# A fused attention and feed-forward block: order of the first and last items, x1 staged in pairs, two weight loads on another queue

### What is the reference?

```python
def attn(x, W_qkv, temp, W_out, b_out):
    w = (x @ W_qkv.T).reshape(B, N, h, d).transpose(0, 2, 1, 3)
    norm = jnp.sqrt(jnp.sum(w * w, axis=-2, keepdims=True))
    w_normed = w / jnp.maximum(norm, 1e-12)
    logits = jnp.sum(w_normed * w_normed, axis=-1) * temp[None, :, :]
    Pi = jax.nn.softmax(logits, axis=1)
    Pi_n = Pi / (jnp.sum(Pi, axis=-1, keepdims=True) + 1e-08)
    dots = jnp.einsum('bhn,bhnd->bhd', Pi_n, w * w)[:, :, None, :]
    out = -(w * Pi[..., None]) / (1.0 + dots)
    return out.transpose(0, 2, 1, 3).reshape(B, N, D) @ W_out.T + b_out

def ffn(x, weight, disha):
    pooled = x.reshape(*x.shape[:-1], 256 // 64, 64).sum(axis=-2)
    return jnp.einsum('bsd,od->bso', x, weight) + pooled @ disha

x = x + attn(layernorm(x), W_qkv, temp, W_out, b_out)
x = x + ffn(layernorm(x), weight, disha)
```

### What does the change do?

Four things are edited. SyncE, not ScalarE, issues the loads of the query weight and of disha, behind the first half of x. In step 2, VectorE makes the first `x1t_lo` of item 0 before `u_ch` of item 1, and ScalarE normalises the second half of item 2 earlier. For item 14, the layer norm's rstd is made in halves, TensorE runs the first feed-forward product before it spreads Pi of item 15, and VectorE makes `x1t_lo` earlier and the statistics between the short hops. For item 15, all of x1 is staged in four pairs of tiles, alternately through `spread` and `stage`, between the output projections.

```diff
--- before.py
+++ after.py
@@ -287,6 +287,8 @@
                     if isinstance(b, int) and b == 0:
 
                         sp.dma_start(x_tok[:, 0, 0:HT], x_dram[0, :, 0:HT]).then_inc(first_loaded, 16)
+                        sp.dma_start(raw_q[:], w_qkv.rearrange("(c p) d -> p c d", p=P)).then_inc(q_loaded, 16)
+                        sp.dma_start(raw_d[:], disha).then_inc(d_loaded, 16)
                         sp.dma_start(x_tok[:, 0, HT:TILES], x_dram[0, :, HT:TILES]).then_inc(x_loaded[0], 16)
                     else:
                         if isinstance(b, int) and b in (2, 3):
@@ -401,19 +403,21 @@
             def step(i, s):
 
                 sums = there(i - 2) and not last(i - 2)
-                if last(i - 2):
-
-                    q = s % 2
-                    pool.wait_ge(last_stats_half, 1)
-                    half_rstd(0, q, ln2_stats, ln2, last_chain, last_rstd_half, slice(0, HT))
-                    pool.wait_ge(stats2_ready, B)
-                    half_rstd(1, q, ln2_stats, ln2, last_chain, rstd2_ready, slice(HT, TILES))
+                if i - 2 >= B - 2:
+
+                    b, q, n = i - 2, s % 2, i - B
+                    pool.wait_ge(last_stats_half, n + 1)
+                    half_rstd(2 * n, q, ln2_stats, ln2, last_chain, last_rstd_half, slice(0, HT))
+                    if last(i - 1):
+                        split_u(i - 1, 0)
+                    pool.wait_ge(stats2_ready, b + 1)
+                    half_rstd(2 * n + 1, q, ln2_stats, ln2, last_chain, rstd2_ready, slice(HT, TILES))
                 elif there(i - 2):
 
                     b, q = i - 2, s % 2
                     reach(pool, stats2_ready, b + 1)
                     half_rstd(b, q, ln2_stats, ln2, ln2_chain, rstd2_ready)
-                if there(i - 1):
+                if there(i - 1) and not last(i - 1):
                     split_u(i - 1, 0)
                 if sums:
                     result(i - 2, s % 2, 0)
@@ -463,9 +467,6 @@
 
         @block.scalar
         def _(act):
-            act.dma_start(raw_q[:], w_qkv.rearrange("(c p) d -> p c d", p=P)).then_inc(q_loaded, 16)
-            act.dma_start(raw_d[:], disha).then_inc(d_loaded, 16)
-
             act.wait_ge(const_chain, 4)
             nc.scalar.activation(table_probe[:], ones[:, 0:1], ACT.Copy)
             act.wait_ge(q_loaded, 16)
@@ -510,7 +511,12 @@
 
             def save_z(b, q, k):
 
-                if k == 0:
+                if b == B - 2:
+                    if k == 0:
+                        act.wait_ge(last_rstd_half, 1)
+                    elif k == PAIRS // 2:
+                        act.wait_ge(rstd2_ready, b + 1)
+                elif k == 0:
                     reach(act, rstd2_ready, b + 1)
                 reach(act, out_ready, PAIRS * b + k + 1)
                 reach(act, z_done, PAIRS * b + k + 1)
@@ -601,10 +607,10 @@
             u_high_part(0, 1, 0)
             save_rows(1)
             u_high_part(0, 1, 1)
+            normalise(2, 0, 2, 1)
             exponents(1)
             pi_high(1)
             staged_hi(xt_staged, 5, half(xt_hi, 0), xt_hi_ready)
-            normalise(2, 0, 2, 1)
             save_pi_rows(1)
             own_rowsums(1)
             staged_hi(xt_staged, 6, half(xt_hi, 1), xt_hi_ready)
@@ -618,6 +624,11 @@
                     staged_hi(x1t_staged, 2 * (i - 2) + 1, half(x1t_hi, 0), x1t_hi_ready)
                     save_w(i, s % 2, 1)
                     save_w(i, s % 2, 2)
+                elif last(i - 2):
+                    for k in range(PAIRS):
+                        cols = slice(2 * k * P, (2 * k + 2) * P)
+                        staged_hi(x1t_pair_staged, k + 1, x1t_hi[:, :, cols], x1t_pair_hi,
+                                  (stage[:] if k % 2 else spread_halves)[:, :, 0:2 * P])
                 else:
                     staged_hi(x1t_staged, 2 * (i - 2) + 1, half(x1t_hi, 0), x1t_hi_ready)
                     if there(i):
@@ -625,12 +636,7 @@
                         save_w(i, s % 2, 1)
                 if last(i - 1):
                     u_high(i - 1, 0)
-                if last(i - 2):
-                    for k in range(PAIRS // 2, PAIRS):
-                        cols = slice(2 * k * P, (2 * k + 2) * P)
-                        staged_hi(x1t_pair_staged, k - 1, x1t_hi[:, :, cols], x1t_pair_hi,
-                                  (spread_halves if k == PAIRS // 2 else stage[:])[:, :, 0:2 * P])
-                else:
+                if not last(i - 2):
                     staged_hi(x1t_staged, 2 * (i - 2) + 2, half(x1t_hi, 1), x1t_hi_ready)
                 if there(i) and i > 2:
                     save_w(i, s % 2, 2)
@@ -835,7 +841,7 @@
             def last_result():
 
                 b, q = B - 1, (B - 1) % 2
-                dve.wait_ge(last_rstd_half, 1)
+                dve.wait_ge(last_rstd_half, 2)
                 for k in range(PAIRS):
                     if k == PAIRS // 2:
                         dve.wait_ge(rstd2_ready, B)
@@ -867,7 +873,7 @@
                 ins = nc.vector.bn_stats(ln2_stats[:, q, t], x1[:, q, t])
                 if t == TILES - 1:
                     ins.then_inc(stats2_ready, 1)
-                elif t == HT - 1 and last(b):
+                elif t == HT - 1 and b >= B - 2:
                     ins.then_inc(last_stats_half, 1)
 
             def softmax(i, s):
@@ -1007,9 +1013,9 @@
                 for n in range(3):
                     attention_hop(i - 1, 0, n)
                     second_stats(i - 2, s % 2, HT + 1 + n)
-                attention_u(i - 1, (s - 1) % 2, 0)
                 if i == 2:
                     staged_lo(x1t_hi_ready, 1, half(x1t_lo, 0), half(x1t_hi, 0), x1t_lo_ready)
+                attention_u(i - 1, (s - 1) % 2, 0)
 
                 staged_lo(x1t_hi_ready, 2 * (i - 2) + 2, half(x1t_lo, 1), half(x1t_hi, 1), x1t_lo_ready)
 
@@ -1050,30 +1056,42 @@
             attention_hop(b, 0, 1)
             second_stats(b - 1, 1 - q, 3)
             attention_hop(b, 0, 2)
+            staged_lo(x1t_hi_ready, 2 * (b - 1) + 1, half(x1t_lo, 0), half(x1t_hi, 0), x1t_lo_ready)
+            residual(b - 1, (b - 1) % RING, 2)
             attention_u(b, q, 0)
-            residual(b - 1, (b - 1) % RING, 2)
             residual(b - 1, (b - 1) % RING, 3)
-            staged_lo(x1t_hi_ready, 2 * (b - 1) + 1, half(x1t_lo, 0), half(x1t_hi, 0), x1t_lo_ready)
-            for t in range(HT, TILES):
-                second_stats(b - 1, 1 - q, t)
             attention_sums(b, q, 1)
             attention_hop(b, 1, 0)
+            second_stats(b - 1, 1 - q, HT)
+            attention_hop(b, 1, 1)
+            second_stats(b - 1, 1 - q, HT + 1)
+            attention_hop(b, 1, 2)
+            second_stats(b - 1, 1 - q, HT + 2)
             staged_lo(x1t_hi_ready, 2 * (b - 1) + 2, half(x1t_lo, 1), half(x1t_hi, 1), x1t_lo_ready)
-            attention_hop(b, 1, 1)
-            attention_hop(b, 1, 2)
+            second_stats(b - 1, 1 - q, HT + 3)
             attention_u(b, q, 1)
             split_u_parts(b, 1)
-            for k in range(PAIRS - 1):
-                x1_pair(b, k)
-            staged_lo(x1t_hi_ready, 2 * b + 1, half(x1t_lo, 0), half(x1t_hi, 0), x1t_lo_ready)
-            residual(b, b % RING, PAIRS - 1)
-            for k in range(PAIRS // 2, PAIRS):
+
+            def x1t_low(k):
+
                 cols = slice(2 * k * P, (2 * k + 2) * P)
-                staged_lo(x1t_pair_hi, k - 1, x1t_lo[:, :, cols], x1t_hi[:, :, cols], x1t_pair_lo,
-                          (spread_halves if k == PAIRS // 2 else stage[:])[:, :, 0:2 * P])
-                if k == PAIRS // 2:
-                    for t in range(TILES - 2, TILES):
-                        second_stats(b, q, t)
+                staged_lo(x1t_pair_hi, k + 1, x1t_lo[:, :, cols], x1t_hi[:, :, cols], x1t_pair_lo,
+                          (stage[:] if k % 2 else spread_halves)[:, :, 0:2 * P])
+
+            x1_pair(b, 0)
+            residual(b, b % RING, 1)
+            x1t_low(0)
+            second_stats(b, q, 2)
+            second_stats(b, q, 3)
+            residual(b, b % RING, 2)
+            x1t_low(1)
+            residual(b, b % RING, 3)
+            second_stats(b, q, 4)
+            second_stats(b, q, 5)
+            x1t_low(2)
+            second_stats(b, q, 6)
+            second_stats(b, q, 7)
+            x1t_low(3)
             last_result()
 
         @block.tensor
@@ -1144,8 +1162,10 @@
                     pe.wait_ge(out_ready, PAIRS * (b + 1) + 1)
                 else:
                     reach(pe, z_saved, PAIRS * b + 1)
-                if k >= PAIRS // 2 and last(b):
-                    pe.wait_ge(x1t_pair_lo, k - 1)
+                if last(b):
+                    if k == 0:
+                        pe.wait_ge(x1_ready, PAIRS * b + 3)
+                    pe.wait_ge(x1t_pair_lo, k + 1)
                 elif k % 2 == 0:
                     reach(pe, x1t_lo_ready, 2 * b + k // 2 + 1)
```

(17 more changed lines are left out.)

### What did one profiled run look like?

One profiled execution on the slowest core, in us unless ns is written; L12 is line 12 of the kernel. 1 busy time (PEld: TensorE's weight loads), 2 busy tenths in 40 slices (PEclk: granted clock), 3 DMA queues, 4 the chain that ended last, 5 costly groups with the idle time before them and its releaser, 6 DMA issues.

```text
span 402.5 us, 8336 instructions
## 1 busy us (share of the span) xinstructions
PE 389.7 (97%) x3019; PEld 355.5 (88%) x3019; DVE 337.8 (84%) x831; ACT 289.7 (72%) x640; POOL 308.7 (77%) x320
## 2 busy tenths in 40 slices
PE   8898989999999999999999999999999999999896
PEld 7576879999898989989898998989899998988885
DVE  4999978988888888888888898798889887787985
ACT  2787687795968779595977869597776969584340
POOL 2596478889797888889697888969788896945391
PEclk9999999999999999999999999999999999999999
DMA  7420020504114050502305050220505020202023
GB/s 271 143 103 2 7 99 1 211 2 156 55 54 157 2 210 1 181 30 85 126 1 211 2 209 2 103 107 2 209 2 210 0 106 3 105 2 91 15 85 125
DMA packets 6536, 35.07 MB, mean 87 GB/s; under 512 B 928, under 2 KB 1888, under 8 KB 2656
## 3 DMA queue, kind: packets, MB, share of 16 engines
q1 hardware_dynamic: 6144, 34.21, 22.6%
q10 hardware_dynamic: 352, 0.33, 0.3%
HBM read 17.76 MB, written 16.78 MB: 86 GB/s over the span
## 4 chain that ended last, share of the span: by engine, by line
PE 87%; DVE 7%; issue 2%; ACT 2%; DMA 1%; POOL 1%; DVEq 0%; ACTq 0%; SPq 0%
PE acc L1133 44%; PE acc L1122 19%; PE stage L1082 13%; PE logit L1175 4%; PE spread L1201 3%; PE logit L1082 2%; DVE ln_stats L734 2%; DMA x_tok<-in_L_attn_x_dram 1%; DVE x1t_lo L678 1%; DVE w_sq L794 1%; DVE u_ch L816 1%; DVE ln_stats L867 1%; DVE xt_lo L678 1%; PE acc L1082 1%; ACT xn L549 0%
## 5 line engine op out<-in xcount | busy, mean ns | idle before, releaser
L351 POOL TENSOR_TENSOR x<-x,z_scaled 128x512 f32<-128x512 f32 x60 | 77.7, 1308 | 14.1 <-ACT z_scaled L519 14.1
L338 POOL TENSOR_TENSOR u_lo<-u_ch,u_hi 128x1024 fp32r<-128x1024 f32 x29 | 70.0, 2413 | 7.5 <-ACT u_hi L500 7.4
L343 POOL TENSOR_TENSOR x_tok<-x_tok,bias 128x2048 f32<-128x2048 f32 x16 | 73.9, 4624 | 0.0
L482 ACT ACTIVATE x1t_hi<-stage 128x1024 fp32r<-128x1024 f32 (+1 forms) x32 | 32.5, 1016 | 35.9 <-PE stage L1082 35.9
L1133 PE MATMUL acc<-wf_hi,x1t_hi 128*128 128x256 f32 x256 | 54.4, 294 | 0.5 <-DVE x1t_lo L678 0.5
L1133 PE MATMUL acc<-wo_hi,u_hi 128*128 128x256 f32 x256 | 54.0, 292 | 0.5 <-ACT z_scaled L519 0.4
L858 DVE TENSOR_TENSOR x<-x_tok,acc 128x512 f32<-128x512 f32 x64 | 42.3, 678 | 14.4 <-PE acc L1133 14.2
L369 POOL TENSOR_TENSOR ln_rstd<-ln_var,neg_half 128x8 f32<-128x8 f32 (+1 forms) x33 | 51.9, 1574 | 2.6
L1133 PE MATMUL acc<-wf_hi,x1t_lo 128*128 128x256 f32 x256 | 51.6, 283 | 0.0
L1133 PE MATMUL acc<-wo_hi,u_lo 128*128 128x256 f32 x256 | 51.5, 283 | 0.0
L1133 PE MATMUL acc<-wo_lo,u_hi 128*128 128x256 f32 x256 | 51.4, 282 | 0.0
(11 more groups left out here) (117 smaller groups left out, 908.7 us busy)
## 6 DMA issues: line engine op xcount, KB each, us to landing
x_tok<-in_L_attn_x_dram SPq DMA_DIRECT2D x15, 1024.0 KB, 5.6
out_dram<-x SPq DMA_DIRECT2D x15, 1024.0 KB, 4.2
x_tok<-in_L_attn_x_dram SPq DMA_DIRECT2D x2, 512.0 KB, 5.9
out_dram<-x SPq DMA_DIRECT2D x4, 256.0 KB, 2.5
raw_q<-in_L_attn_W_qkv_dram ACTq DMA_DIRECT2D x1, 256.0 KB, 5.4
raw_f<-in_L_ffn_weight_dram SPq DMA_DIRECT2D x1, 256.0 KB, 5.2
raw_o<-in_L_attn_W_out_dram SPq DMA_DIRECT2D x1, 256.0 KB, 5.5
bias<-in_L_attn_b_out_dram SPq DMA_DIRECT2D x1, 128.0 KB
```

The lines of the kernel that those rows point to most:

```text
L338: nc.gpsimd.tensor_tensor(u_lo[:, c], u_ch[:, c], u_hi[:, c].bitcast(F32), ALU.subtract).then_inc(u_lo_ready, 1)
L343: nc.gpsimd.tensor_tensor(x_tok[:, slot], x_tok[:, slot], bias[:].unsqueeze(1).to_broadcast([P, TILES, D]), ALU.add).then_inc(biased, 1)
L351: nc.gpsimd.tensor_tensor(x1[:, q, pair], x1[:, q, pair], z_scaled[:, pair], ALU.add).then_inc(out_ready, 1)
```

### What were the times without the change?

| | |
|---|---|
| time, median of 3 runs | 404.36 us (404.27 to 404.42) |
| the profiled execution's own time | 404.24 us |
| its span | 402.5 us |
| TensorE (PE) busy | 389.7 us, 97% of the span |
| VectorE (DVE) busy | 337.8 us, 84% |
| ScalarE (ACT) busy | 289.7 us, 72% |
| GpSimd (POOL) busy | 308.7 us, 77% |
| chain that ended last | PE 87%, DVE 7%, issue 2%, ACT 2%, DMA 1%, POOL 1% |

### What was predicted before the run?

TensorE, busy 97% of the span, was taken to bound the kernel, so only its waits could be won: 404.36 - 0.1 (start) - 1.0 (step 2) - 0.2 (end) = 403.1 us, range 402.2 to 404.1.

### Faster or slower?

About level: a run takes 0.48% less time than it did.

The kernel after takes 402.45 us (median of 6 runs, 402.10 to 402.71) against 404.39 us (404.27 to 404.61, 6 runs): a ratio of 0.9952, 95% interval 0.9941 to 0.9962, so 1.9 us faster. The profiled execution took 402.71 us, the slowest of the six, with a span of 400.9 us against 402.5 us.

A forecast was written before the change was run, and what follows sets the result against it.

The forecast's parts named there:

- The wait in step 2: TensorE idles 1.06 us before staging x1's second half; x1t_lo first removes the whole wait, 1.0 us lasting to the end.
- The end: Last two items: last projection starts 0 to 0.4 us later, staging in pairs removes a 0.51 us wait; net 0.2 us.
- The second half: Last item: staging in pairs removes TensorE's wait of 0.51 us before the last feed-forward products.
- The start: Kernel start: x up to about 1 us earlier, mostly hidden by 44 filler transposes running to 8.27; 0.1 us won.
- The strongest way to slower: Query weight after 7 us delays first projection 1 us, last u_ch 1 us later: 405.2 us; slower by over 0.2%: 0.05.

### Why the kernel is faster, and where the prediction was right and wrong

The kernel went from 404.39 to 402.45 us, and the main cause is in step 2. VectorE now makes x1t_lo of item 0 ahead of u_ch of item 1, so TensorE no longer waits for the staging buffer. That swap alone took the kernel before from 404.29 to 403.22 us (ratio 0.9969, 0.9958 to 0.9981), and the stretch around it shrank from 10.53 to 9.34 us. The second cause is the staging of the last item in pairs between its output projections: alone, with item 14's rstd in halves, 404.41 to 403.40 us (0.9970 to 0.9988), and 13.10 us in place of 13.86 us from the first output projection of the last item to the last product. By their medians alone (1.07 and 1.01 us) the two can't be ranked; by the traces they are 1.20 and 0.76 us. The new order of item 14 costs 0.25 us. By the traces these three sum to -1.20 - 0.76 + 0.25 = -1.71 us. The loads, alone -0.25 us by the medians with an interval that holds zero, could make up the rest of the measured -1.94 us, but that isn't proven.

**The forecast of 403.1 us, by 1.3 us faster.** The direction and the place of the largest gain were right. The size was 0.6 us short, and each of the three terms was too small or not settled.

**The wait in step 2, taken as 1.0 us.** The mechanism was right: the wait went whole, u_ch, now 1.1 us later behind that staging, held up nobody, and TensorE, dense from there to item 14, carried the gain on (310.22 and 310.18 us in the stretch between). The term was mis-sized because it took the idle time in the bracket, 1.06 us. From start to start 1.20 us were lost. These are the last products before the wait, and what followed them, before and after:

```profile
53.61 0.61 PE L1122 MATMUL acc<-xt_lo,wq_hi 128*128 128x512 f32 x2
55.28 1.09 PE L1082 MATMUL stage<-ident,x 128*128 128x128 f32 x8 [1.06 <-DVE x1t_lo L678]
```

```profile
53.78 0.61 PE L1140 MATMUL acc<-xt_lo,wq_hi 128*128 128x512 f32 x2
54.26 1.09 PE L1100 MATMUL stage<-ident,x 128*128 128x128 f32 x8
```

A pair of products shown as 0.61 us is followed by the next instruction 0.48 us after its start when nothing waits. A wait begins to cost at that point, 0.13 us before the bracket starts to count: 1.67 - 0.48 = 1.19 us.

**The end, taken as 0.2 us net.** Its two halves were judged right in kind. The first, that the last output projection would start 0 to 0.4 us later because VectorE has the same work ahead of the last u_ch, was borne out: 0.25 us later, and with the old order put back the 0.27 us came back. VectorE had no spare time to move: u_ch starts 10.17 us behind the staging of item 14, against 9.89 us before, and the new order has a wait of VectorE that the old one hasn't (0.46 us on TensorE's spread). The feed-forward product filled TensorE's wait of 1.46 us only in appearance, since it came back as 1.45 us two products later, where x1t_lo is again what ends it. The second half was mis-sized: the wait of 0.51 us, read from the bracket again, was worth 0.76 us, which is the same reading error. In the kernel before:

```profile
391.08 0.60 PE L1082 MATMUL spread<-ident,x 128*128 128x128 f32 x4
...
392.19 0.50 PE L1133 MATMUL acc<-wf_hi,x1t_hi 128*128 128x256 f32 x2 [0.51 <-DVE x1t_lo L678]
```

1.11 us pass from the start of the transposes to the product, against 0.36 us in the kernel after (390.26 to 390.62): 0.75 us.

**The start, taken as 0.1 us.** That x would come up to 1 us earlier was right in kind (0.70 and 0.74 us). The step that failed is the reason for counting so little of it: that the filler transposes run to 8.27 us "whatever has landed" and so hide x. In the kernel before, TensorE waits for x once the filler is done. PEld is its weight load:

```profile
8.40 0.42 PEld L1082 LDWEIGHTS acc<-ident,raw_q 128*128 128x128 f32 x4 [0.38 <-DVE raw_q L923]
...
9.55 0.91 ACT L567 ACTIVATE xn<-x_tok,ln_rstd 128x256 f32<-128x256 f32 x2 [2.40 <-POOL ln_rstd L377]
```

VectorE centres the weight only behind the statistics of x, and ScalarE's part of the normalised x ends at 10.46 us, just ahead of its staging at 10.61 us. In the three profiles with the loads where they were, and in the one with 32 filler transposes, the first projection starts 6.81 or 6.82 us behind the first statistics of x. In the four with moved loads and 44 or 38 transposes it starts 4.01 or 4.02 us behind the filler's end. So there are two bounds, and the later one decides: x in the kernel before (6.07 + 6.81 = 12.88 us), the filler in the kernel after (9.26 + 4.02 = 13.28 us).

How much the moved loads win therefore depends on the filler's length in that execution, and the same 44 transposes took 6.42 to 7.63 us in the six profiles that have them. They are issued 213 ns apart until TensorE's clock rises and 109 ns apart from then on, and in the profile after it rose 2.05 us later. With the 6.61 us of the profile before, the first projection would start at 8.27 + 4.02 = 12.29 us, 0.59 us earlier (an estimate); with the 7.61 us of the profile after it starts 0.40 us later. The fillers were longer in the three profiles with moved loads (7.11, 7.61 and 7.63 us) than in the three without (6.42, 6.61 and 6.79 us). Whether that is chance or caused by the loads isn't shown; with the loads moved and 32 transposes, TensorE's rate rose as early as in the kernel before (5.02 and 4.94 us). With the loads moved alone the kernel took 404.04 us over runs from 403.50 to 404.79 us, against 404.29 us, so the worth of the start stays open. Less filler moves its bound forward: with 32 transposes in the kernel after, the first projection started at 12.13 us in place of 13.28 us in the profiles, with x as the bound again. But the median, 402.12 us, gained only 0.33 us, with overlapping intervals.

**The strongest way to slower** (the query weight lands well after 7 us; u_ch 1 us later) didn't happen: the weight's first use starts at 6.17 to 6.36 us in the five profiles where it is second on one queue, against 5.90 to 6.25 us in the three where it has its own, and the last u_ch came only 0.28 us later behind the staging of item 14. The Trainium skill (DMA: Bandwidth & Descriptors, "Queues, rings and completion order") says that each DMA engine takes turns between the queue rows that have work for it. The traces agree: with x and the weight on two queues, VectorE had the first half of x at 5.72 to 6.07 us (three profiles), and with both on one at 5.25 to 5.43 us (five profiles).

That ScalarE normalises the second half of item 2 earlier was taken as worth nothing. It wasn't tried by itself. The exponents behind it start at 41.58 us in the kernel after and at 41.41 us before, the same 0.17 us by which that whole execution was late.

### What carries over to other kernels?

To price a wait on a pipelined TensorE, compare starts: the distance from the last instruction before the wait to the first behind it, less that distance where nothing waits. The idle time in the bracket was 12% short for one wait here and a third short for another. Where two engines hand work back and forth, filling the wait of one does nothing if the other has the same work left before the next hand-over: add up that engine's work first. A filler of a fixed number of instructions ahead of loaded data is a bound of its own: earlier data wins only as far as that bound, and when the filler's length changes from one execution to the next, so does the win.

### What did the runs show of the hardware?

The rate of TensorE's first transposes doubles during the filler, and not at the same time in every execution. TensorE alone in two stretches with the same start (in brackets the number of matmuls), the kernel before and then the kernel after:

```profile
1.00:5.00 4.00, 3.35 (x16) 1.00 0.67 193
1.00:7.00 6.00, 5.34 (x34) 1.00 0.80 266
```

```profile
1.00:5.00 4.00, 3.35 (x16) 1.00 0.66 192
1.00:7.00 6.00, 5.35 (x25) 1.00 0.78 243
```

The columns are the stretch, its length, TensorE's busy time and matmuls, the granted clock, the DMA share and GB/s. From 5 to 7 us 18 transposes are added before and 9 after, with the engine busy all along since 1.66 us. Record by record, the starts of the filler's transposes lie 213 ns apart and then 109 ns apart. The rows give the granted clock as 1.00, the level of 2.4 GHz, throughout. But the trace's own records of that clock begin only at 4.94 us before and at 6.99 us after, within 0.2 us of the first shorter spacing, and ahead of them it has none. So a 1.00 ahead of the first record says nothing of the clock there, while the spacing does. In the six profiles with 44 transposes that first record lies at 4.57 to 7.04 us, and the later it lies, the longer the filler: 6.42 us for the first and 7.63 us for the last. What sets that moment, these runs don't show. The Trainium skill (TensorE: Matmul & The Clock Gate, "What's actually happening") says that a kernel's first matmuls run at half the clock and that their number differs from run to run. The traces agree with both: the spacing halves, and the filler has 13 to 25 spacings of 213 ns.
